# A graph-network kernel: where the x gathers stand in layer 0's chain of state rows, and how far ahead they run

**Trace summary.** The page is one execution under the profiler, slowest core; times in us unless marked ns, Lnnn a source line. Parts: engine busy times, 40 slices in busy tenths (PEclk is TensorE's granted clock), DMA queues, the critical chain, the costliest instruction groups (busy, mean ns, idle before and its releaser), DMA issues. The chain is left out here.

```text
span 5150.8 us, 31557 instructions
## 1 busy us (share of the span) xinstructions
PE 1951.3 (38%) x6434; PEld 1291.6 (25%) x6434; DVE 2858.0 (55%) x7972; ACT 1200.9 (23%) x2584; POOL 3622.7 (70%) x3172
## 2 busy tenths in 40 slices
PE   1655555554122122221766656433333223222320
PEld 0222222222111111111433333322232222222220
DVE  4666665664344444443766666565666455555555
ACT  0222222221122222221222222222222122222222
POOL 6566666653677777775777777677777688888874
PEclk8777777776555555555666666655555555555555
DMA  6111111110333332331333333344444343434338
GB/s 253 48 43 49 43 43 49 43 42 25 84 84 85 84 84 74 84 84 47 50 51 48 48 48 48 51 94 94 94 88 86 66 88 71 82 71 88 71 69 315
DMA packets 389501, 395.08 MB, mean 77 GB/s; under 512 B 248521, under 2 KB 281210, under 8 KB 389306
## 3 DMA queue, kind: packets, MB, share of 16 engines
q1 hardware_dynamic: 223098, 322.91, 19.9%
q0 software_dynamic: 166208, 70.15, 13.1%
HBM read 255.97 MB, written 136.83 MB: 76 GB/s over the span
## 5 line engine op out<-in xcount | busy, mean ns | idle before, releaser
L1248 POOL DMA_INDIRECT sums<-e_part,sum_at x392 | 656.3, 1674 | 183.2 <-issue 113.7
L1381 PE MATMUL e_psB<-e_WB,e_hT 128*128 128x512 f32 x392 | 328.6, 935 | 293.3 <-DVE e_prod L1443 293.3
L1223 PE MATMUL e_psV<-e_V,e_same 128*128 128x33 f32 x1176 | 278.7, 349 | 400.0 <-ACT e_part L1930 361.1
L1248 POOL DMA_INDIRECT square_sums<-e_part,square_at x196 | 332.6, 1697 | 77.7 <-issue 57.4
L1223 PEld LDWEIGHTS e_psV<-e_V,e_same 128*128 128x128 f32 x1176 | 251.9, 276 | 464.0 <-issue 339.0
L496 POOL DMA_INDIRECT softmax<-e_new,softmax_at x196 | 194.4, 992 | 213.3 <-DVE e_new L720 161.8
L992 DVE TENSOR_TENSOR e_new<-e_old,kept 128x66 f32<-128x66 f32 x98 | 22.9, 234 | 564.0 <-DMA e_old<-maxes,max_at 563.8
L284 PE MATMUL e_psT<-ident,H 128*128 128x128 f32 x98 | 33.7, 447 | 781.5 <-ACT H L277 781.5
L284 PE MATMUL e_psT<-ident,e_h 128*128 128x128 f32 x294 | 104.7, 422 | 583.8 <-ACT e_h L1768 256.4
L589 PE MATMUL e_psX<-e_WB,e_hT 128*128 128x425 f32 x392 | 283.5, 818 | 88.9 <-DVE e_prod L728 64.1
L491 POOL DMA_INDIRECT e_old<-softmax,softmax_at x196 | 190.0, 969 | 168.3 <-DMA softmax<-e_new,softmax_at 99.3
(11 more groups left out here) (300 smaller groups left out, 7000.2 us busy)
## 6 DMA issues: line engine op xcount, KB each, us to landing
H<-softmax SPq DMA_DIRECT2D x33, 816.0 KB, 5.0
softmax<-H SPq DMA_DIRECT2D x1, 26656.0 KB, 74.7
H<-maxes SPq DMA_DIRECT2D x33, 792.0 KB, 5.7
maxes<-zeros SPq DMA_DIRECT2D x49, 528.0 KB, 4.6
sums<-zeros SPq DMA_DIRECT2D x49, 528.0 KB
e_keys<-keyT_src SPq DMA_DIRECT2D x98, 256.0 KB, 3.7
e_keys<-keyT_dst SPq DMA_DIRECT2D x98, 256.0 KB, 3.7
d_S<-square_sums SPq DMA_DIRECT2D x17, 792.0 KB, 8.8
```

The lines of the kernel that those rows point to most:

```text
L1223: last = nc.tensor.matmul(psV[:, j, :], same[:, j, :], V[:, j, 0:width], start=True, stop=not first)
L1248: nc.gpsimd.indirect_dma_start(out=sums, out_offset=rows_at(at, G * g + j), in_=part[g % 2][:, j, :], in_offset=None, compute_op=ALU.add). ...
L1381: nc.tensor.matmul(psB[j % 2][:, :, :].rearrange("p f b -> p (f b)"), hT[:, 0, :], WB2[:, j, :, :].rearrange("p f b -> p (f b)"), start=Tr ...
```

**Old kernel.**

- median of 3 runs: 5157.29 us (5155.14 to 5162.35)
- the profiled execution's own time: 5152.53 us
- its span in the profile: 5150.8 us
- busy: PE, VectorE (DVE), ScalarE (ACT), GpSimd (POOL): 1951.3, 2858.0, 1200.9, 3622.7 us
- GpSimd waiting to scatter `softmax` for the merge (L496 behind L720): 161.8 us in 58 waits
- GpSimd waiting to gather `softmax` for a scatter to land (L491): 99.3 us in 51 waits
- first gather and first scatter of `softmax`: begin at 110.2 and 141.0 us
- last scatter of `softmax`: begins at 1292.8 us
- first gather of layer 1 (L879): begins at 1303.0 us

**Reference program.**

```python
edge_index = jnp.stack([src, dst])
h = jnp.maximum(_layernorm(x, axis=-1), 0.0)
x = x + _L0_gnn_ref(h, edge_index, edge_attr_2, weight, root_weight, att_weight, bias)

def _L0_gnn_ref(x, edge_index, pseudo, weight, root_weight, att_weight, bias):
    row, col = (edge_index[0], edge_index[1])
    basis, widx = _spline_basis(pseudo)              # 4 of 25 taps for each edge
    xw = jnp.einsum('nf,kfo->nko', x, weight)
    gathered = xw.reshape(-1, F_OUT)[col[:, None] * KTOT + widx]
    msg = jnp.einsum('es,esf->ef', basis, gathered)
    x_root = x @ root_weight
    alpha = x_root[row] @ att_weight[:F_OUT] + msg @ att_weight[F_OUT:]
    alpha = jnp.where(alpha > 0, alpha, NEG_SLOPE * alpha)
    amax = segment_max(alpha, row)
    ex = jnp.exp(alpha - amax[row])
    denom = segment_sum(ex, row)
    att = ex / (denom[row] + 1e-16)
    return segment_sum(msg * att[:, None], row) + x_root + bias
```

**Patch.** Between the four steps of the chain stand 2, 2, 2 and 2 x gathers in place of 3, 2, 3 and 0, and they are for the group 16 ahead in place of 8. So 128 x gathers in place of 64 are issued before the first gather of the chain, and the last 16 groups in place of the last 8 have none.

```diff
-LEAD0 = 8
+LEAD0 = 16
...
             for g in range(LEAD0):
                 start_x(g)
                 gather_x(g, range(2 * G))
             pool.wait_ge(s_at, 1)
             pool.wait_ge(s_zero, 16)
...
                 gather_state(g, (0, 1))
-                ahead(0, 3)
+                ahead(0, 2)
                 pool.wait_ge(merged, 2 * g + 1)
                 pool.nop(nofuse=True)
                 scatter_state(g, (0, 1))
-                ahead(3, 5)
+                ahead(2, 4)
                 pool.wait_ge(state_out[0], 16 * g + 16)
                 pool.wait_ge(state_out[1], 16 * g + 16)
                 pool.nop(nofuse=True)
                 gather_state(g, (2, 3))
-                ahead(5, 8)
+                ahead(4, 6)
                 pool.wait_ge(merged, 2 * g + 2)
                 pool.nop(nofuse=True)
                 scatter_state(g, (2, 3))
+                ahead(6, 8)
```

**Predicted.** Layer 0 was taken to end with the chain of softmax gathers and scatters, issued in order by GpSimd. Start, groups with x gathers and end gave 42 + 16 - 11 = +47 us: 5204 us, range 5183 to 5222 us.

**Effect.** The edit cost 0.78% of the run time.

| | before | after |
|---|---|---|
| median | 5159.82 us | 5200.62 us (5192.06 to 5203.54) |
| ratio | | 1.0078, 95% interval 1.0066 to 1.009 |
| span of the profiled execution | 5150.8 us | 5196.1 us |
| first scatter of `softmax` begins | 141.0 us | 183.92 us |
| mean group with x gathers | 24.14 us (41 groups) | 24.60 us (33 groups) |

The kernel is slower by 40.8 us. In the profiled executions layer 1 begins 42.4 us later, so the loss lies in layer 0. (Times of groups are differences between the first scatters of successive groups in the timeline of GpSimd; groups are counted from 0. All intervals are 95% intervals of the ratio to the kernel before.)

A forecast was written before the change was run, and what follows sets the result against it.

The forecast's parts named there:

- The start: Before the chain's first scatter: 64 more x gathers run to about 176 us, first scatter near 182.7 not 141.0, +42 us.
- the terms given behind 176 us: Between the last early x gather and first scatter: 2.2 us for the chain's two gathers, 3.7 us for the merge.
- A group with x gathers: Groups of layer 0's chain with x gathers: 24.3 us each, 0.5 above before; +16 us over 32 groups.
- +0.85 us: After each scatter in a group: two x gathers take 2.8 us where landing took 1.95.
- The base of 23.8 us: Time read for a group with x gathers before the change, from which the 0.5 us increase was counted.
- The other side: Second merge waits only 3.7 us: groups about 22.5 us, 32 save 42 us, about 5146 us; held unlikely, chance of faster 0.04.
- The end: Last groups of layer 0's chain: eight more without x gathers, 22.4 in place of 23.8 us each, -11 us.
- The sum: Whole kernel: 42 + 16 - 11 = +47 us, 5204 us, later layers starting later but otherwise unchanged.

**Why the forecast of a slower kernel held, and which of its steps did not.**

The main cause is the start. The change issues 64 more x gathers before the first step of the state chain, in the same in-order queue, and so the first scatter of the chain comes at 183.9 in place of 141.0 us, +42.9 us. With the x rows fetched 16 groups ahead and nothing else changed, it comes at 183.7 us and the kernel is 25.0 us slower. The new places alone (2, 2, 2 and 2 x gathers between the four steps, still 8 groups ahead) cost 17.7 us. Together they cost 40.8 us.

**The start.** Forecast: 42 us, since 64 gathers of 1.25 us end near 176 us and only part of them fits into GpSimd's idle time before the first merge. Measured: 42.9 us. The mechanism is the one forecast; its small terms are not exact. The gathers ended at 177.7 us, since GpSimd paused once for 1.99 us among them (at 159.15), and the terms given behind 176 us, 2.2 and 3.7 us, add up to 181.9 us where 182.7 was put down. Together they left the forecast of the first scatter 1.2 us short of the measured 183.9 us. The cost is not in proportion to the number of gathers: with 12 groups ahead, 32 more gathers moved the first scatter by 1.9 us only, and the next 32 by 40.8 us, 1.28 us each. The reason is that in the kernel before VectorE came to the first merge in its own order of work only near 139 us, long behind the state gathers of 110.2 us, and ended it at 140.2 us (its timeline; it waited for nothing):

```profile
138.67 0.28 DVE L755 TENSOR_TENSOR e_V<-e_msg,e_V 128x128 f32<-128x128 f32 x1
138.87 0.15 DVE L708 TENSOR_TENSOR e_new<-e_old,e_part 128x2 f32<-128x2 f32 x1
...
139.97 0.23 DVE L720 TENSOR_TENSOR e_new<-e_kept,e_added 128x66 f32<-128x66 f32 x1
```

**A group with x gathers.** Forecast: 24.3 us, 0.5 above the 23.8 us read for the kernel before. Measured: means of 24.60 and 24.14 us, 0.46 apart, 14.4 us over the first 33 groups. The difference came out near the forecast, but both ends of it were 0.3 us too low, and one term was wrong and one missing:

- The forecast built the group up from one without x gathers (22.4 us), in which each scatter takes 1.95 to 1.97 us to land. Two x gathers in place of either wait were put at +0.85 us; both gaps became 2.88 us, +0.91 and +0.93. This step was right.
- 0.5 us were added for an x gather that takes 1.49 us behind the first scatter. This was a wrong step: a slow gather of the old order was taken for a fixed cost. In the new order it takes 0.99 us. The slow one goes with what VectorE has just begun at that moment (see the last section).
- The second merge wait was left as it is without x gathers, 5.5 to 5.8 us (5.56 in the median). It became 6.06 us, +0.5. This step was missing, and by luck it made up for the one before it. All of what lies above 3.8 us in this wait goes with SyncE's transfers, as shown below; why two x gathers in front make it 0.5 us longer than none is not shown.
- With the forecast's own terms, 22.4 + 2 x 0.85 + 0.5, a group comes to 24.6 us, the measured mean; 24.3 was put down, a discount without a reason.
- The base of 23.8 us came from one group. Every sixth group takes 25.3 to 25.5 us in the kernel before, with a pause of GpSimd in it, and the mean is 24.14.

Set against the kernel before, the change took 0.36 and 0.49 us out of the two gaps of columns 0 and 1 and put 0.61 and 0.93 us into the gap before the second scatter and the one behind it: +0.69 us in the medians. The place from which x gathers were taken matters too: the three that stood before the second scatter (4.1 us) had been hidden in the wait for the merge, of which 1.7 us were still left behind them, so moving one away gained nothing there. The difference of the means is only 0.46 us because the pause in every sixth group costs 1.5 us in the kernel before (25.41 against 23.88 us) and 0.6 us in the kernel after (25.13 against 24.51 us). That the forecast's 0.5 is near it is therefore partly luck.

**Why the second merge waits longer than the first.** SyncE issues a key load (256 KB) and a clear of `maxes` (528 KB) for a later group at the moment when GpSimd gathers columns 2 and 3; those state rows then land late, and VectorE stands idle for them (4.58 us in one group of the kernel after). The runs settle it. With the clear moved behind the second merge, the gap from this gather to its scatter fell from 6.06 to 4.36 us, and with key load and clear moved to 3.79 us, close to the 3.72 us of columns 0 and 1; the x gathers ahead in the queue were untouched. The section "Issuing engines are not separate DMA queues" of the Trainium skill's page "DMA: Bandwidth & Descriptors" says that transfers started by SyncE and by GpSimd end up on the same 16 DMA engines and interleave; the traces agree, with 2.3 us of that gap coming and going with SyncE's transfers.

The trace of the kernel before held a sign of it. Its last key load and clear are issued at 1203.66 and 1204.02 us. The second scatter behind them still waited 5.49 us, that of each of the four groups that follow only 3.7 to 3.8 us (timeline of SyncE and GpSimd):

```profile
1203.66 0.32 SPq L224 DMA_DIRECT2D e_keys<-keyT_src  x1
1204.02 0.43 SPq L219 DMA_DIRECT2D maxes<-zeros  x1
...
1209.55 0.99 POOL L496 DMA_INDIRECT softmax<-e_new,softmax_at  x1 [5.49 <-DVE e_new L720]
...
1229.92 0.99 POOL L496 DMA_INDIRECT softmax<-e_new,softmax_at  x1 [3.73 <-DVE e_new L720]
```

**The other side.** Forecast as the strongest way to a faster kernel: the second merge waits only 3.7 us, 22.5 us a group and about 5146 us, and unlikely, as that wait had stayed long at another moment of the gather. It did not happen by the change, since the new places leave SyncE's transfers where they were. It did happen when those were moved: with key load and clear both issued behind the second merge, the kernel after took 22.6 us a group and 5125.3 us in all. The measure of a group was about right, its trigger was not in the change. The reason given for calling it unlikely was weak: the groups without x gathers that were read, in which the wait stayed long, still had their key load and clear beside the gather.

**The end.** Forecast: -11 us for eight more groups without x gathers. Measured: -13.3 us for groups 33 to 40 (178.9 against 192.2 us), as these took 24.0 us on average before and not 23.8; and +3.2 us in the groups behind them, for which the forecast had no term.

**The sum.** 42.9 + 14.4 - 13.3 + 3.2 = 47.2 us at the last scatter, where 42 + 16 - 11 = 47 were forecast. That these agree is luck: the terms are off by 0.9, 1.6, 2.3 and 3.2 us and cancel. Of this, 4.9 us were given back between the last scatter and the first gather of layer 1: 5.2 us in place of 10.1. That gap is 5.2 to 5.4 us in all runs with 16 groups ahead and 10.1 to 12.6 us in those with 8 or 12. What sets it stays open. The forecast of 5204 us is 3 us above the time, but it stood on 5157.3 us for the kernel before, whose median is now 5159.8: the change was forecast at +47 us and measured at +40.8, 6 us less.

**What to carry to other kernels.**

Before filling an idle wait with other work, compare the lengths: here 2.9 us of x gathers went into 1.95 us of landing, in a chain in which every step waits for the last, and part of them came from a place where a longer wait had hidden them. Early work in this in-order queue was nearly free up to the moment when the first merge was ready (32 gathers for 1.9 us), and cost its full length after that (32 gathers for 40.8 us); find that moment in the trace before choosing how far ahead to fetch. And when two equal steps of a loop wait for unequal times, look at what the other queues issue in that stretch: moving the clear of each group by a few microseconds was worth 59 us, more than the whole change cost.

**What the runs showed that had not been expected.**

- With the places 3, 2, 3 and 0 the first x gather behind the first scatter took 1.44 to 1.51 us in place of 0.99, in 36 of the 41 groups of the kernel before and in most groups of the three other runs with these places. With 2, 2, 2 and 2 it takes 0.99 to 1.0 us. The timelines separate the two. In all slow cases VectorE had begun its comparison of keys (`e_same`) 0.04 to 0.11 us before the gather began; where the gather began first, it took at most 1.0 us in all eight traces. One of each, before and after:

```profile
529.89 0.68 DVE L768 TENSOR_TENSOR e_same<-e_keys,key_src 128x512 f32<-128x512 f32 x1
529.94 1.49 POOL L482 DMA_INDIRECT X<-in_x_dram,node_src  x1 [0.30 <-issue]
```

```profile
530.22 0.99 POOL L482 DMA_INDIRECT X<-in_x_dram,node_src  x1 [0.30 <-issue]
530.51 0.68 DVE L769 TENSOR_TENSOR e_same<-e_keys,key_src 128x512 f32<-128x512 f32 x1
```

In the first pair the comparison begins 0.05 us before the gather, in the second 0.29 us behind its start. No run moved this instruction alone, so that it is the cause is not shown.

- Every sixth group, that is every 96 indirect DMAs, GpSimd pauses between the two DMAs of a pair in which it otherwise waits 0.30 us. In the kernel before the pause is 1.8 us, at 209.00 in a pair of gathers and at 349.17, 494.12, 638.83, 784.18, 929.16 and 1073.75 in a pair of scatters. In the kernel after it is 0.9 us, at 326.29, 474.12, 621.51, 769.45 and 917.18 in a pair of gathers. What causes it, and why it is shorter there, stays open.
- Moving 784 KB of SyncE's transfers away from the gathers did not make them free: where no x gather covers it, they lengthened the landing of a scatter from 1.94 to 2.96 us in the median, and to 3.87 us at most.
